# Linear attention on 16 images: outputs of the last image set back by two chunks, its queries transposed into another ring, last store in halves

## The diff under test

A half step is now counted as `half` from 0. The dictionary `output_at` says which half step does which block of outputs. From half step 260, the first with queries of the last image, to half step 275, the last with queries, every fourth (263, 267, 271, 275) has no outputs. The outputs end four half steps (two chunks) later. TensorE's, VectorE's and SyncE's loops follow this table. The queries of the last 8 chunks are transposed into the chunk's own slot of `xsp` instead of `qt`, without the wait for the outputs two chunks older. The last chunk's store is issued as two stores of 128 channels, each when its half is finished.

```diff
--- before.py
+++ after.py
@@ -41,6 +41,17 @@
     XR = 3 * NCH
     SR = 12
     LOADS = 8
+
+
+
+    LAST_SUMS = 2 * (NC + QLAG - NCH)
+    output_at = {}
+    half = 2 * OLAG
+    while len(output_at) < 2 * NC:
+        if not (LAST_SUMS <= half < 2 * (NC + QLAG) and (half - LAST_SUMS) % 4 == 3):
+            output_at[half] = len(output_at)
+        half += 1
+    HALVES = half + 1
 
     xd = x.rearrange("b (h p) y z -> b p h (y z)", p=P)
     od = out.rearrange("b (h p) y z -> b p h (y z)", p=P)
@@ -129,6 +140,10 @@
 
         def ps_q(unit):
             return ps[:, 4 + unit % 2, :].rearrange("p (n c) -> p n c", n=2)
+
+
+        def turned(g):
+            return qt[:, g % 2] if g < NC - NCH else xsp[:, g % SR]
 
         def ps_two(bank):
             return ps[:, bank, :].rearrange("p (g c) -> p g c", g=H)
@@ -153,6 +168,7 @@
         s_set = sem("s_set")
         s_load = [sem(f"s_load{k}") for k in range(LOADS)]
         s_store = sem("s_store")
+        s_last = sem("s_last")
         s_bst = sem("s_bst")
         s_stat = sem("s_stat")
         s_gvar = sem("s_gvar")
@@ -204,6 +220,11 @@
 
             def store(g):
                 b, j = divmod(g, NCH)
+                if g == NC - 1:
+                    for h in range(H):
+                        sp.wait_ge(s_out, H * g + h + 1)
+                        sp.dma_start(od[b, :, h, bass.ds(j * CH, CH)], xs[:, g % XR, h]).then_inc(s_last, 16)
+                    return
                 sp.wait_ge(s_out, H * (g + 1))
                 if g:
                     sp.wait_ge(s_store, 16 * g)
@@ -221,9 +242,9 @@
 
             def turn_q(g):
                 sp.wait_ge(s_qlo, 2 * (g + 1))
-                if g >= 2:
+                if 2 <= g < NC - NCH:
                     sp.wait_ge(s_o, H * (g - 1))
-                sp.dma_start_transpose(qt[:, g % 2].rearrange("p l h (n c) -> p (l h n) c", c=P),
+                sp.dma_start_transpose(turned(g).rearrange("p l h (n c) -> p (l h n) c", c=P),
                                        qs[:, g % 2].rearrange("p l h n c -> p (l h n c)")
                                        ).then_inc(s_qt[g % 2], 16)
 
@@ -243,18 +264,22 @@
             for g in range(LEAD):
                 load(g)
             turn_x(0)
-            for s in range(NC + OLAG + 1):
-                if 0 <= s - OLAG - 1 < NC:
-                    store(s - OLAG - 1)
-                if 0 <= s - QLAG - 1 < NC:
+            for half in range(HALVES):
+                s, i = divmod(half, 2)
+                g, h = divmod(output_at.get(half - 1, 0), 2)
+                if h and g < NC - 1:
+                    store(g)
+                if i == 0 and 0 <= s - QLAG - 1 < NC:
                     turn_q(s - QLAG - 1)
-                if s + 1 < NC:
+                if i == 0 and s + 1 < NC:
                     turn_x(s + 1)
-                if s and s % NCH == 0 and s <= NC:
+                if i == 0 and s and s % NCH == 0 and s <= NC:
                     turn_between(s // NCH - 1)
-                if s + LEAD < NC:
+                if i == 0 and s + LEAD < NC:
                     load(s + LEAD)
-            sp.wait_ge(s_store, 16 * NC)
+            store(NC - 1)
+            sp.wait_ge(s_store, 16 * (NC - 1))
+            sp.wait_ge(s_last, 16 * H)
 
         @block.gpsimd
         def _(pool):
@@ -580,11 +605,11 @@
                 stage()
             projection()
             stages = []
-            for s in range(NC + OLAG + 1):
+            for s in range(HALVES // 2 + 1):
                 for i in range(2):
                     u = 2 * s + i
                     uq = 2 * (s - QLAG) + i - 1
-                    uo = 2 * (s - OLAG) + i - 1
+                    uo = output_at.get(u - 1, -1)
                     if 0 <= uq < 2 * NC:
                         denominators(uq)
                     if 0 <= uo < 2 * NC:
@@ -688,7 +713,7 @@
                     pe.wait_ge(s_out, u - 1)
                 at = slice(i * P, (i + 1) * P)
                 for h in range(H):
-                    q_high, q_low = qt[:, g % 2, 0, h, :], qt[:, g % 2, 1, h, :]
+                    q_high, q_low = turned(g)[:, 0, h, :], turned(g)[:, 1, h, :]
                     T.matmul(ps[:, 6 + i, :], mt[:, b % 2, h, 0, at], q_high, start=(h == 0), stop=False)
                     T.matmul(ps[:, 6 + i, :], mt[:, b % 2, h, 0, at], q_low, start=False, stop=False)
                     last = T.matmul(ps[:, 6 + i, :], mt[:, b % 2, h, 1, at], q_high, start=False, stop=(h == H - 1))
@@ -722,7 +747,7 @@
             last.then_inc(s_pv, 1)
             pe.wait_ge(s_wtlo, 1)
 
-            for s in range(NC + OLAG):
+            for s in range(HALVES // 2 + 1):
                 for i in range(2):
                     u = 2 * s + i
                     if u < 2 * NC:
@@ -736,10 +761,10 @@
                         product(s // NCH - 1)
                     if 0 <= s - QLAG < NC:
                         queries(2 * (s - QLAG) + i)
-                    if 0 <= s - OLAG < NC:
+                    if u in output_at:
                         if s % NCH == 2 and i == 1:
                             pe.wait_ge(s_mlo, min(s // NCH, B))
-                        outputs(2 * (s - OLAG) + i)
+                        outputs(output_at[u])
 
 
 def newton(V, step, r, v, t1, t2, res):
```

## What the kernel has to compute

```python
y = group_norm(x, groups=32)                          # per image and group
qkv = einsum('oc,bcn->bon', w_qkv, y)                 # o = 3*256, interleaved q, k, v
q, k, v = relu(qkv[..., 0]), relu(qkv[..., 1]), qkv[..., 2]
v = concat([v, ones])                                 # a 257th column gives the denominator
kv = einsum('bnc,bnv->bcv', k, v)                     # one 256 x 257 sum per image
o = einsum('bnc,bcv->bnv', q, kv)
o = o[..., :-1] / (o[..., -1:] + 1e-5)
out = x + batch_norm(einsum('oc,bcn->bon', w_proj, o))
```

## Baseline

| | |
|---|---|
| time, median of 3 runs | 1427.61 us (1427.29 to 1429.79) |
| profiled execution: its time | 1428.27 us |
| profiled execution: its span | 1426.5 us |
| PE busy | 1379.2 us, 97% |
| VectorE (DVE) busy | 992.4 us, 70% |
| ScalarE (ACT) busy | 886.3 us, 62% |
| GpSimd (POOL) busy | 473.2 us, 33% |
| store of a chunk: KB, issue to landing | 512.0 KB, 3.2 us |
| transpose of queries: issue to landing | 4.5 us |

### One profiled run, no edit

How to read it: one execution, slowest core, us unless ns; L and a number is a source line. 1 busy time by engine, 2 the same in 40 slices (tenths; PEclk the granted TensorE clock), 3 DMA queues, 4 the chain that set the end, 5 groups by cost and what they waited for, 6 DMA issues and landing times.

```text
span 1426.5 us, 29279 instructions
## 1 busy us (share of the span) xinstructions
PE 1379.2 (97%) x10964; PEld 1071.4 (75%) x10964; DVE 992.4 (70%) x2242; ACT 886.3 (62%) x2278; POOL 473.2 (33%) x391
## 2 busy tenths in 40 slices
PE   3889999999999999999999999999999999999997
PEld 2678777777777777777777777777777777777764
DVE  5557867677686776867667686776868677675565
ACT  2456666656666665666666666666666666666663
POOL 2553333324333333334334333333333333343100
PEclk8999999999999999999999999999999999999999
DMA  6788998989999898998989889898989989787587
GB/s 206 148 175 181 212 202 197 213 197 210 195 203 215 192 225 191 208 210 192 213 192 222 201 190 215 189 222 199 202 211 200 214 189 222 178 168 158 136 175 177
DMA packets 637165, 279.80 MB, mean 196 GB/s; under 512 B 570976, under 2 KB 571232, under 8 KB 637024
## 3 DMA queue, kind: packets, MB, share of 16 engines
q1 hardware_dynamic: 635664, 277.66, 87.7%
q10 hardware_dynamic: 1360, 0.27, 0.1%
HBM read 68.16 MB, written 67.11 MB: 95 GB/s over the span
## 4 chain that ended last, share of the span: by engine, by line
PE 85%; DMA 1%; ACT 1%; DVE 1%; issue 0%; ACTq 0%
PE ps L692 7%; PE ps L675 7%; PE ps L676 7%; PE ps L677 7%; PE ps L694 7%; PE ps L693 7%; PE ps L657 7%; PE ps L659 7%; PE ps L658 7%; PE ps L638 7%; PE ps L639 7%; PE ps L640 7%; DMA late<-late 1%; PE ps L707 0%; PE ps L708 0%; PE ps L709 0%
## 5 line engine op out<-in xcount | busy, mean ns | idle before, releaser
L280 POOL TENSOR_TENSOR xsp<-xn,xsp 128x1024 f16<-128x1024 f32 x128 | 272.0, 2125 | 719.4 <-ACT xsp L308 719.4
L333 ACT ACTIVATE late<-ps,rden 128x256 f16<-128x256 f32 x512 | 214.5, 470 | 258.0 <-DVE rden L522 258.0
L514 DVE SCALAR_TENSOR_TENSOR klo<-ps,khi 128x512 f16<-128x512 f32 x256 | 177.1, 692 | 245.0 <-ACT khi L314 244.7
L638 PE MATMUL ps<-wkh,xsp 128*128 128x256 f16 x1024 | 280.9, 274 | 11.2 <-POOL xsp L280 11.2
L657 PE MATMUL ps<-xt,khi 128*128 128x258 f16 x1024 | 280.2, 274 | 9.8 <-DVE klo L514 6.0
L659 PE MATMUL ps<-xt,klo 128*128 128x258 f16 x1024 | 280.9, 274 | 0.0
L640 PE MATMUL ps<-wkh,xsp 128*128 128x256 f16 x1024 | 280.9, 274 | 0.0
L639 PE MATMUL ps<-wkl,xsp 128*128 128x256 f16 x1024 | 280.9, 274 | 0.0
L675 PE MATMUL ps<-by,xsp 128*128 128x256 f16 x1024 | 278.8, 272 | 0.9 <-DVE late L528 0.9
L677 PE MATMUL ps<-by,xsp 128*128 128x256 f16 x1024 | 279.1, 273 | 0.0
L676 PE MATMUL ps<-by,xsp 128*128 128x256 f16 x1024 | 279.0, 272 | 0.0
(11 more groups left out here) (95 smaller groups left out, 1771.6 us busy)
## 6 DMA issues: line engine op xcount, KB each, us to landing
xs<-in_x SPq DMA_DIRECT2D x128, 512.0 KB, 4.5
out<-xs SPq DMA_DIRECT2D x128, 512.0 KB, 3.2
xt<-xsp SPq DMA_TRANSPOSE x128, 4.8
late<-late SPq DMA_TRANSPOSE x128, 4.5
late<-in_L_conv_w_qkv SPq DMA_DIRECT2D x1, 768.0 KB, 5.4
late<-in_L_conv_w_proj ACTq DMA_DIRECT2D x1, 256.0 KB, 5.6
by<-bx SPq DMA_TRANSPOSE x16, 4.8
bn<-in_L_conv_bn_gamma ACTq DMA_DIRECT2D x1, 1.0 KB, 7.6
```

What stands on the lines that cost most here:

```text
L638: T.matmul(k_out, x_hi[:, h, at], wkh[:, h, :], start=(h == 0), stop=False)
```

## Timing with the edit

The kernel needs nearly the same time, 0.29% less.

The kernel takes 1423.68 us (median of 14 runs) against 1427.82 us of the kernel before on the same chip. The ratio is 0.9971 with a 95% interval of 0.9964 to 0.9978, so it is faster by 2.2 to 3.6 thousandths. The profiled execution has a span of 1422.1 us, against 1426.5.

A forecast was written before the change was run, and what follows sets the result against it. The end was taken as a chain of last queries, transpose and last outputs, with TensorE nearly full; last matmul 4 us earlier plus perhaps 0.4 us from half stores gave 1423.2 us, range 1420.8 to 1426.2.

The forecast's parts named there:

- The mechanism: Last 60 us: TensorE nearly full but idles 5.2 us for transposes; moving four output blocks behind the last queries ends 4 us earlier.
- Where the last queries end: Last image's queries: up to 5.2 us earlier, 2.5 us of it counted, so they end near 1407.8 instead of 1410.3.
- What follows them: Behind the last queries: six blocks (7.8 us) run until the transpose lands near 1415.9; last matmul ends at 1418.5.
- The clock: Last chunk's twelve matmuls: TensorE works until the transpose, so the clock should hold and they take 2.6 us instead of 4.5.
- The half stores: Kernel's end: storing the last chunk in halves gives perhaps 0.4 us.
- The strongest way to the other side: At emptied half steps: crowded transposes keep `qs` full, queries stall, costing 5.2 - 1.9, end at 1431 us; slower: chance 0.06.

## Afterwards

### Why the prediction was right on the time, and which of its steps missed

**The main cause** is that outputs which used to run between the last queries now run behind them, while the last transposes are under way. In the kernel before, TensorE waited 5.2 us for transposes in the last 60 us, 3.2 of them ahead of the last chunk, and that chunk's twelve matmuls then took 4.5 us. With the outputs put back to their old place and the rest of the change kept, both returned (5.2 us of waits, 4.1 us for the twelve matmuls) and the kernel took 1426.92 us, a ratio of 1.000 to the kernel before; the whole change takes 1423.68 us, a ratio of 0.9971.

**The sum.** Two gains and two losses, read from the traces: 5.2 us of waits gone, 1.9 us from the last chunk's clock (4.5 us to 2.6), 1.8 us of new waits of queries at the emptied half steps (those without outputs), 1.4 us of a new wait for a finish. That is 3.9 us. From the product to the last finish the traces differ by 4.2, so 0.3 is not accounted for; the medians differ by 4.1.

**The mechanism was foreseen**: TensorE busy but stopped by transposes, the last chunk's outputs slow after the long wait, part of the gain given back at the emptied half steps. The time, 1423.2 us, was close. Single steps were not, and the closeness is in part luck: the last queries ended 1.8 us earlier than forecast, and an unforeseen wait of 1.4 us and an end 0.6 us longer than forecast, from the last finish on, took that back.

**Where the last queries end: mis-sized.** It was forecast that four output blocks (of six matmuls, 1.3 us each) leave the stretch ahead of the last queries, that 2.7 of their 5.2 us are lost again, and that the last queries end 2.5 us earlier. They end 4.3 us earlier (1406.0 against 1410.3), 3.9 of it counted from the product of the last image's sums, up to which both programs are the same. One of the four blocks had stood behind the last queries all along, since queries come first in a half step; three blocks of 1.3 us moved. And 1.5 us of the waits for transposes lay ahead of the last queries and vanished too, which the sum had left out. Three blocks (3.9), plus those old waits (1.5), less the new ones at the emptied half steps (1.8), is 3.6 of the 3.9.

**What follows them: one wait was missed.** The forecast let the blocks behind the last queries run without a stop. They stop once, for 1.4 us: the third block writes the bank of PSUM (the memory for results of matmuls) that the first one wrote, and VectorE takes up the first block's finish only behind the low parts of the last queries (1408.69 to 1409.16), which stand ahead of it in VectorE's program. So of the 1.8 us by which the last queries came earlier than forecast (1406.0 against 1407.8), the last matmuls kept 0.6 (1417.9 against 1418.5). The forecast also had the last outputs wait for their transpose, landing near 1415.9, 4.9 us after its issue; it was issued at 1409.2, landed 4.3 us later, and no matmul waited for it.

**The clock held, as forecast.** In the kernel before TensorE idled 3.2 us, ran four matmuls of the last chunk at 0.22 us and then fell to 0.43; the granted clock over those 4.5 us was 0.62, a mean of full speed, 2.4 GHz, and half of it, 1.2. The stretch in the kernel before (busy us of PE, PEld, DVE, ACT, POOL, then granted clock, DMA share, GB/s):

```profile
1418.10:1422.60 4.50, 4.41 (x12) 1.38 (x12) 0.80 (x2) 0.00 (x0) 0.00 (x0) 0.62 0.14 54
```

After the change it is 1.00 up to the last matmul. With the outputs in their old place and 24 matmuls without use put into that wait, the last chunk ran at 1.00 too, and the kernel took 1425.0 us, a ratio of 0.9981 to the kernel before, instead of 1.000 without these matmuls. So a part of the gain, 1.3 us by the trace, needs no shorter wait at all.

The Trainium skill, in "TensorE: Matmul & The Clock Gate", section "Wait — 56ns, not 53.3ns?", gives 215.7 ns from start to start of matmuls with 512 columns at 2.4 GHz and 426.7 ns at 1.2 GHz. The trace agrees: 0.22 and 0.43 us. Its section "HAM oscillation — how this bites in real kernels" tells of a kernel whose TensorE lost the full clock in its waits for data, and that ran faster when its loop was reordered to do more matmuls before each wait. The runs here agree: with matmuls in the wait, of use (the changed kernel) or not (the 24 without use), the granted clock is 1.00 where it was 0.62.

**The half stores: the gain forecast for them was not there with the set-back.** Some 0.4 us were forecast from the smaller last store. From the last finish to the end it took 3.95 us before and takes 4.17 now, so the end got no shorter. But with the last chunk stored in one piece behind the wait for the store before, the same stretch took 5.5 us, since outputs back to back bring the stores closer together; in one piece without that wait it took 4.1. So beside outputs back to back the last store must not wait for the one before, which is worth 1.3 us; its halves are worth nothing there. With the outputs in their old place they were worth something: the same stretch took 3.2 us, 0.7 less than before. The forecast took over a gain that the set-back by two chunks uses up.

**The strongest way to the other side did not come about with the ring; without it the queries did stall, for another reason.** The fear was that transposes closer together get in each other's way, so that queries stall on the two slots of `qs`, and that the kernel ends at 1431 us. In the changed kernel transposes land in 4.4 us (4.6 before), the DMA share is 0.84 to 0.91 where it was 0.93 to 0.96, and queries wait only 0.6 us behind each of three emptied half steps. With the queries of the last image kept in the two slots of `qt`, transposes waited for the set-back outputs (seven times, 33.7 us in total) but still landed in 4.3 us, queries waited up to 3.6 us, and the kernel took 1440.62 us, 1% longer than before.

**How far to set back was not needed in full.** A set-back by one chunk took 1423.45 us, ratio 0.9971, the same. With it 1.6 us of waits for transposes are left, 0.8 of it for the last one, but with one emptied half step ahead of the last queries instead of three it waits 0.3 us there instead of 1.8, and its stores are less crowded: 3.3 us from the last finish to the end against 4.2.

### What to carry to other kernels

Where a pipeline drains, look at what the busiest engine has left to do while the last item passes through its longest step: independent work kept back until then is worth its own waits and, on TensorE, the clock of what follows. Keep back about as much as that latency (here some 7.5 us from the last queries to the landed transpose, and four to six blocks of 1.3 us, the two amounts tried), and first make sure that no buffer is given free by the work that is kept back. When the end is shortened, look again at orderly waits between stores that cost nothing while stores were far apart.

### What the runs showed of the hardware that was not expected

In the kernel before, the clock did not fall during the wait but after it. Rows of TensorE's timeline there (start us, us, what; in brackets the idle time before and its cause):

```profile
1418.07 0.39 PE L692 MATMUL ps<-late,mt 128*128 128x512 f16 x1 [3.23 <-DMA late<-late]
...
1418.73 0.38 PE L692 MATMUL ps<-late,mt 128*128 128x512 f16 x1
1418.94 0.58 PE L693 MATMUL ps<-late,mt 128*128 128x512 f16 x1
1419.31 0.63 PE L694 MATMUL ps<-late,mt 128*128 128x512 f16 x1
```

TensorE resumes at 1418.07 at full speed and is slow from 1418.94 on, for all the rest. The granted clock of the wait itself is 1.00 (1414.9 to 1418.0). Looking at the first matmul behind a wait is thus not enough to see what the wait cost. Nor is the fall always so late, or the wait so long: in the run with the queries of the last image kept in the two slots of `qt`, a wait of 2.44 us was followed by a granted clock of 0.54 (1399.4 to 1403.0), and behind waits of 3.60 and 5.21 us the matmuls were slow from the first or second on.

A store of 256 KB landed in 2.0 us when nothing else was under way (the change without the set-back), and in 2.9 to 3.0 us when two of them followed a store of 512 KB closely (the whole change); the last ones of 512 KB landed in 2.7 us (one piece, behind a wait for the one before) to 2.9 us (without that wait). Halving a last store can thus cost what it saves.
